# Routing of the first two groups in one step, and the shared expert's first weight split a step sooner

**Trace summary.** How to read it: one execution, slowest core, us unless ns; L and a number is a source line. 1 busy time by engine, 2 the same in 40 slices (tenths; PEclk the granted TensorE clock), 3 DMA queues, 4 the chain that set the end, 5 groups by cost and what they waited for, 6 DMA issues and landing times.

```text
span 482.8 us, 15235 instructions
## 1 busy us (share of the span) xinstructions
PE 400.9 (83%) x4319; PEld 335.1 (69%) x4320; DVE 323.0 (67%) x1212; ACT 324.4 (67%) x672; POOL 318.6 (66%) x394
## 2 busy tenths in 40 slices
PE   4576899999999999979989999999999998990000
PEld 3454687778777777759878888888888887880000
DVE  2467898898888786517766767677777676660522
ACT  2243776666677666229989999999999998990000
POOL 7243777667766777725676777677777767784665
PEclk9995999999999999989999999999999999996555
DMA  7826525263424611444555555655555555633998
GB/s 197 244 67 197 155 76 140 75 158 117 132 78 132 195 52 57 162 135 136 188 184 188 191 196 187 196 190 196 191 196 196 194 194 174 208 120 114 309 378 275
DMA packets 65041, 81.71 MB, mean 169 GB/s; under 512 B 8453, under 2 KB 43657, under 8 KB 65001
## 3 DMA queue, kind: packets, MB, share of 16 engines
q1 hardware_dynamic: 47912, 59.18, 39.1%
q0 software_dynamic: 8640, 17.84, 11.0%
q10 hardware_dynamic: 8448, 4.20, 2.9%
HBM read 33.90 MB, written 24.02 MB: 120 GB/s over the span
## 4 chain that ended last, share of the span: by engine, by line
POOL 25%; PE 22%; issue 22%; DMA 7%; DVE 7%; SPq 4%; ACT 1%; POOLq 1%; DVEq 0%; ACTq 0%
POOL routed_parts L503 16%; PE banks L745 7%; PE banks L727 5%; POOL routed_rows L484 5%; DMA w<-routed_parts 4%; POOL meta L511 2%; PE banks L781 2%; DMA rows<-routed_rows 2%; POOL w L518 2%; PE banks L765 2%; PE banks L893 1%; SPq L348 1%; PE banks L706 1%; PE banks L908 1%; SPq L358 1%
## 5 line engine op out<-in xcount | busy, mean ns | idle before, releaser
L503 POOL DMA_INDIRECT routed_parts<-y,meta x142 | 139.4, 982 | 69.6 <-issue 51.3
L484 POOL DMA_INDIRECT routed_rows<-row,slots x128 | 125.0, 976 | 51.2 <-issue 35.6
L1305 DVE SCALAR_TENSOR_TENSOR h<-h 128x512 f16<-128x512 f32 x142 | 98.8, 696 | 49.6 <-ACT h L659 44.5
L893 PE MATMUL banks<-xT,w 128*128 128x256 f16 x852 | 117.9, 276 | 2.6 <-issue 0.9
L908 PE MATMUL banks<-w_t,h 128*128 128x128 f16 x1704 | 107.0, 219 | 1.2 <-DVE h L1305 1.1
L908 PEld LDWEIGHTS banks<-w_t,h 128*128 128x128 f16 x1704 | 100.9, 98 | 3.3 <-DVE h L1305 1.3
L656 ACT ACTIVATE h<-banks 128x512 f32<-128x512 f32 x142 | 82.9, 584 | 20.7 <-PE banks L893 16.1
L659 ACT ACTIVATE h<-h 128x512 f16<-128x512 f32 x142 | 89.5, 630 | 5.1
L893 PEld LDWEIGHTS banks<-xT,w 128*128 x852 | 74.0, 98 | 18.4 <-issue 6.3
L745 PEld LDWEIGHTS banks<-w_s,h_s 128*128 128x128 f32 x512 | 64.2, 192 | 11.3 <-issue 6.5
L745 PE MATMUL banks<-w_s,h_s 128*128 128x128 f32 x512 | 67.4, 278 | 0.0
(11 more groups left out here) (119 smaller groups left out, 472.3 us busy)
## 6 DMA issues: line engine op xcount, KB each, us to landing
w_t<-w SPq DMA_DIRECT2D x71, 320.0 KB
rows<-routed_rows SPq DMA_DIRECT2D x71, 130.0 KB
w<-routed_parts SPq DMA_DIRECT2D x32, 256.0 KB, 4.8
adj_t<-in_adj SPq DMA_DIRECT2D x16, 256.0 KB
out<-x ACTq DMA_DIRECT2D x16, 256.0 KB, 5.5
routed_parts<-y,meta POOLq DMA_INDIRECT x142
b_in<-in_L_ffn_b1p SPq DMA_DIRECT2D x8, 256.0 KB
w_in<-in_L_ffn_W1p SPq DMA_DIRECT2D x8, 256.0 KB
```

The costliest lines, as they stand in the source:

```text
L484: pool.indirect_dma_start(routed, bass.IndirectOffsetOnAxis(ap=slots[:, g.slot3, r, j:j + 1], axis=0), row[:, g.slot3, j, r, :], None).the ...
L503: pool.indirect_dma_start(parts, bass.IndirectOffsetOnAxis(ap=meta32[:, t2.slot4, a, 1:2], axis=0), y[:, t2.slot, a, :], None).then_inc(s_ ...
L893: mm = pe.matmul(banks[:, 4 + u, v * TILE:(v + 1) * TILE], w16_at(at, 0, a, 2 * u + v), xT[:, t0.slot, b, 0:TILE], start=m == 0, stop=m == 2)
L1305: dve.scalar_tensor_tensor(out=h16[:, t0.slot, 1, u, :], in0=h[:, u, :], scalar=HS, in1=h16[:, t0.slot, 0, u, :], op0=ALU.mult, op1=ALU.su ...
```

**Old kernel.**

| | before |
|---|---|
| median of 3 runs | 485.83 us (483.37 to 485.89) |
| the profiled execution | 484.61 us, span 482.8 us |
| PE, DVE, ACT, POOL busy | 83%, 67%, 67%, 66% of the span |
| first stage: 128 row scatters on POOL (L484) | 125.0 us busy, the first at 32.0 us, the last at 207.0 us |
| idle of POOL before those scatters | 51.2 us, of it 35.6 us issue and 15.6 us on `slots` (11 times) |

**Reference program.**

```python
# 64 graphs of 128 nodes, D = 128, F = 512, 8 experts, 2 of them per token
x = x + (adj @ (layernorm(x) @ weight) + bias)
n = layernorm(x)
shared = gelu(n @ W1s + b1s) @ W2s + b2s
rw = softmax(n @ Wr)
topw, topi = top_k(rw, 2)
topw = topw / sum(topw)
mask = sum(one_hot(topi, 8) * topw)
h = gelu(einsum('bsd,edf->bsef', n, W1p) + b1p)
priv = einsum('bsef,efd->bsed', h, W2p) + b2p
out = x + shared + einsum('bsed,bse->bsd', priv, mask)
```

**Change tried.** On the PE, steps 2 and 3 begin with the graph product of group i-1; both then transpose, route and count group i-2 in the same step (before, only step 2 did). The aggregate of group i follows the count in step 2 and precedes it in step 3. On the DVE, both steps take the graph sum first and interleave routing with the roots. The first weight set (the shared expert's) is centred in step 1 in place of step 2, so its sum and its low half are made in step 2 in place of step 3. The layernorm root of step index 3 goes from POOL to the DVE. The first layernorm's statistics of group 3 are taken in step 1, and the load of `x` for groups 2 and 3 is issued before that of the first weights.

```diff
--- before.py
+++ after.py
@@ -45,8 +45,9 @@
 SPARE = EXPERTS * REGION
 SPARE_TILES = EXPERTS - 1
 PADS = EXPERTS + SPARE_TILES
-WEIGHT_STEPS = (2, 4, 6, 7, 9, 11, 12, 14, 16)
-POOL_ROOTS = 4
+PROMPT_STEPS = (2, 3)
+WEIGHT_STEPS = (1, 4, 6, 7, 9, 11, 12, 14, 16)
+POOL_ROOTS = 3
 ROOT_STEPS = 10
 NEGATIVE_GUESS = float(0x5F3759DF - (1 << 31))
 X_LOADS = ((0, 1), (1, 2), (2, 4), (4, 8), (8, 16))
@@ -316,8 +317,8 @@
             load_constants()
             load_x(1)
             load_adj(Group(1))
+            load_x(2)
             load_weights(0)
-            load_x(2)
             load_adj(Group(2))
             load_b2()
             load_adj(Group(3))
@@ -829,12 +830,20 @@
                 mm.then_inc(s_before, 1)
 
             def step(i, g):
-                if i == 2:
-                    turn_x_group(g[2])
-                    turn_adj(g[0])
-                    router_logits(g[2])
+                if i in PROMPT_STEPS:
                     graph_product(g[1])
-                    count_before(g[2])
+                    if i == PROMPT_STEPS[0]:
+                        turn_x_group(g[2])
+                        turn_adj(g[0])
+                        router_logits(g[2])
+                        count_before(g[2])
+                        aggregate(g[0])
+                    else:
+                        turn_adj(g[0])
+                        turn_x_group(g[2])
+                        router_logits(g[2])
+                        aggregate(g[0])
+                        count_before(g[2])
                 else:
                     up(g[4], 0)
                     graph_product(g[1])
@@ -842,20 +851,19 @@
                         mean_of_wg()
                         shift_router()
                     turn_adj(g[0])
-                    if i != 3:
+                    if i - 1 not in PROMPT_STEPS:
                         count_before(g[3])
                     turn_x_group(g[2])
-                up(g[4], 1)
-                if i == 18:
-                    count_rows()
-                down(g[5], 0)
-                if i != 2:
+                    up(g[4], 1)
+                    if i == 18:
+                        count_rows()
+                    down(g[5], 0)
                     router_logits(g[2])
-                up(g[4], 2)
-                down(g[5], 1)
-                aggregate(g[0])
-                up(g[4], 3)
-                down(g[5], 2)
+                    up(g[4], 2)
+                    down(g[5], 1)
+                    aggregate(g[0])
+                    up(g[4], 3)
+                    down(g[5], 2)
                 if i in WEIGHT_STEPS:
                     shift_weights(WEIGHT_STEPS.index(i))
                 down(g[5], 3)
@@ -1223,31 +1231,61 @@
                 ahead = Group(i + 1) if i + 1 < GROUPS else None
                 k = i + 1
                 add_shared(g[6])
-                stats_of_x(ahead)
-                if i == 2:
+                if i == 1:
+                    stats_of_x(ahead)
                     moments_of_x(ahead)
-                    top_values(g[2])
-                    top_indices(g[2])
-                    logit_gap(g[2])
-                    one_hots(g[2])
-                    both_picks(g[2])
                     add_graph(g[1])
-                    places_of_picks(g[2])
                     stats_of_x2(g[1])
-                    row_numbers(g[2])
-                    router_weights(g[2])
                     moments_of_x2(g[1])
                     variances(k)
+                    stats_of_x(Group(3))
+                    moments_of_x(Group(3))
                     normalize2(g[1])
+                elif i in PROMPT_STEPS:
+                    if i != 2:
+                        stats_of_x(ahead)
+                        moments_of_x(ahead)
+                    add_graph(g[1])
+                    stats_of_x2(g[1])
+                    if i - 1 in WEIGHT_STEPS:
+                        sum_weights(WEIGHT_STEPS.index(i - 1))
+                    moments_of_x2(g[1])
+                    variances(k)
+                    halve_bits(k)
+                    top_values(g[2])
+                    guess_root(k)
+                    top_indices(g[2])
+                    square_root(k, 0)
+                    logit_gap(g[2])
+                    scale_root(k, 0)
+                    one_hots(g[2])
+                    better_root(k, 0)
+                    both_picks(g[2])
+                    square_root(k, 1)
+                    scale_root(k, 1)
+                    if i - 2 in WEIGHT_STEPS[1:]:
+                        w2_low(WEIGHT_STEPS.index(i - 2))
+                    better_root(k, 1)
+                    square_root(k, 2)
+                    scale_root(k, 2)
+                    better_root(k, 2)
+                    if i != 2:
+                        normalize2(g[1])
+                    places_of_picks(g[2])
+                    router_weights(g[2])
+                    row_numbers(g[2])
+                    if i == 2:
+                        normalize2(g[1])
                     add_to_seen(g[2])
                 else:
+                    stats_of_x(ahead)
                     add_graph(g[1])
                     moments_of_x(ahead)
                     stats_of_x2(g[1])
-                    if i != 3:
+                    if i - 1 not in PROMPT_STEPS:
                         places_of_picks(g[3])
                     moments_of_x2(g[1])
-                    if i != 3:
+                    if i - 1 not in PROMPT_STEPS:
                         row_numbers(g[3])
                     variances(k)
                     if i == 0:
```

**Estimate beforehand.** The prediction took the pipeline's filling, the first 45 us with engines waiting on each other, as what counts. Its terms summed to about 3.5 us off the start of step 4, passed whole to the end: 482.3 us, range 478.8 to 485.5.

**Outcome.** Run time went down by 1.6%.

The kernel after took 477.36 us (median of 4 runs, 476.65 to 478.13) against 485.62 us for the kernel before (483.37 to 485.89): a ratio of 0.984, 95% interval 0.9807 to 0.9874, so 8.3 us less, 1.6% by the ratio. The profiled executions differ by 6.4 us (span 482.8 to 476.4 us).

A forecast was written before the change was run, and what follows sets the result against it.

The forecast's parts named there:

- The direction, and the path: Pipeline filling, first 45 us: the PE enters step 4 sooner, and that shift passes whole to last scatter and second stage.
- The sum: Start of step 4 on the PE: all savings less the count's cost, about 3.5 us sooner.
- a wait of 4.29 us for the shared expert's weight: PE idle ahead of its first `up` until the DVE wrote the weight's low half; expected to go.
- The normalisation of group 1: Step 2: with the graph product first and the root on the DVE, some 3 to 4 us sooner than 31.82 us.
- The load of x: The DVE's wait of 5.75 us for `x`: about 1 us of the sooner normalisation should come from this load.
- The count of group 1 before the first `up`: Ahead of step 4, with its chain of picks on the DVE: takes back perhaps 1 us.
- The root on the DVE: Step 2, after 1.75 us of waiting for POOL's root: with the product first, normalisation 3 to 4 us sooner.
- POOL's 7.17 us wait for the places of group 1: On POOL: should go, but counted as nothing, since POOL waits again for later groups.
- The granted clock: PE's clock, 0.50 in 40 to 45 us, stays low longer or drops later: 489 us; slower by over 0.5%, chance 0.10.

**Why the prediction was wrong.**

Two words first. `up` is the shared expert's first product; the first one begins step 4 on the PE. "Ahead" says how much sooner than in the kernel before the graph products of the later steps start (6.8 us for the kernel after).

- **The direction, and the path, held.** The prediction said that the gain lies in how much sooner the PE enters step 4, and that this passes whole to the last scatter and on. In the kernel after it does: the first `up` came 6.7 us sooner, every graph product from step 5 to step 16 by 6.8 us, the last scatter by 6.8 us (207.01 to 200.21 us), and the time from there to the end is 275.8 and 276.2 us. It is no rule: with step 3 alone in its old order the first `up` came 7.6 us sooner, but the later steps only 6.0 us.
- **The sum failed.** It gave 3.5 us off the start of step 4, where the traces show 6.7 us. Its own terms were a wait of 4.29 us for the shared expert's weight that would go, a normalisation of group 1 some 3 to 4 us sooner, and 1 us back for the count of group 1. Together they make 6.3 to 7.3 us. The 3.5 us hold only one of the two savings, as if both lay in the same stretch of time. They lie one behind the other: the sooner normalisation brings the PE sooner to the end of its step 3, and the split takes away the wait that began only there. The traces show each: the aggregate of group 3, with which step 3 ended in the old order, ended 3.35 us sooner (35.17 in place of 38.52 us), the wait of 4.3 us behind it went, and the count with its wait took 0.95 us. That makes the 6.7 us.
- **The main cause** of the measured 8.3 us is therefore twofold. About half is the weight. In the kernel before, the first `up` waited 4.29 us until the DVE had written the weight's low half as next to last piece of its step 3. Putting only the split back to step 2 brought back a wait of 3.31 us, cost 3.3 of the 6.8 us, and gave 481.9 us; the split moved in the kernel before, with nothing else, put the later steps 3.1 us ahead. The other half, 3.5 us with everything but the split, is that steps 2 and 3 run sooner. By the single runs its largest piece is the order of step 2: the product of group 1 runs on the PE at 19.62 us in place of 25.55 us, in time in which the PE waited 4.45 us for group 0's half-precision x, so that the DVE has its graph sum, statistics and variances done early. With the product alone put behind the logits again, the DVE was idle for 5.29 us, 4.9 of the 6.8 us were lost, and the kernel took 481.4 us. That is more than the whole of this half: part of the loss belongs to the DVE's new order, which needs the product early. The earlier load of `x` is in this half too. Its parts were not separated further: the product ahead in the kernel before, the DVE's new order, and the statistics of group 3 in step 1 were never run alone.
- **The normalisation of group 1** was put 3 to 4 us sooner. It came 5.1 us sooner (26.76 in place of 31.82 us), of which 2.44 us reached the start of the aggregate of group 3 (34.03 in place of 36.47 us). The other 0.9 us of the 3.35 us at its end came from the pace: its eight matmuls took 1.14 us in place of 2.05 us.
- **The load of x** was put at about 1 us. With the load put back the first `up` was 0.7 us later and the later steps 1.4 us; the second half of that arose in step 4, at a slower pace of the PE. The wait itself fell from 5.75 to 1.74 us; most of that was no gain, since the graph sum behind it waited for the PE until 13.82 us.
- **The count of group 1 before the first `up`** was put at 1 us of loss at the start of step 4. That size was right: the wait and the count take 0.95 us, and with step 3 in its old order the first `up` starts 0.9 us sooner (35.22 against 36.12 us). But the prediction carried it to the end as a loss. There the same work in step 4 costs more, and the new step 3 all in all gains 0.8 us by the trace; the two times (478.3 and 477.4 us) lie closer than their runs spread.
- **The root on the DVE** was named as part of the cause. No gain of it shows: with that one root back on POOL the kernel took 477.5 us and lay 6.7 us ahead. In step 2 POOL is idle, and its 1.64 us run beside the DVE's routing work; the first `up` even came 0.55 us sooner, and slower matmuls in step 4 took that back. In the kernel before, the DVE stood idle for the 1.75 us of that root because its order gave it nothing else to do.
- **POOL's 7.17 us wait for the places of group 1** was rightly counted as nothing. It fell to 0.99 us, and the idle time before the scatters nevertheless grew from 51.2 to 57.4 us.
- **The granted clock**, the strongest way to a slower kernel, cost no more than before. It reads 0.58, 0.74 and 0.66 in the three windows from 25 to 40 us, where before it read 0.63, 0.50 and 0.84 from 35 to 50 us; over 10 to 45 us it is 0.85 against 0.88, with 25.95 us of PE work in place of 20.88 us. The lengths say the same: the eight graph products and aggregates from the aggregate of step 0 up to the product of step 4 took 14.3 us in place of 15.6 us.

The single losses (3.3, 4.9, 1.4, 0.8 and 0.1 us) make 10.5 us and not 6.8: each was taken from the full change, where the parts rest on each other. The smaller ones are also mixed with the pace of the PE in the first 45 us, which differed between kernels even where their order was the same: the aggregate that starts near 16 us took 2.08 us in the kernel after and 1.16 us with only the root put back. The profiled shift of 6.8 us (6.4 us by span) is also smaller than the 8.3 us of the medians; beside the kernel before of the later runs, 484.5 and 484.7 us, the same kernel's 477.36 us would be 7.1 to 7.4 us less. The rest is the spread of the runs, for which no cause was sought.

**What to carry to other kernels.**

While a software pipeline fills, ask of each engine in each step which wait ends last, and add up savings that lie behind one another; only savings in the same stretch hide each other. A one-off piece of work that the first full step needs belongs in an earlier step with idle time. A product whose inputs stand ready belongs ahead of work whose inputs don't, and its consumer's order has to fit: with the DVE's order turned and the product left behind, 4.9 of 6.8 us were lost (the product turned alone was not tried). A shift of the steady steps that is the same in every step, here to 0.1 us, tells where in the kernel a change works, which the total time can't; from one trace of each kernel it doesn't tell how far it varies.

**What the runs showed of the hardware.**

The PE's matmuls run at one of two paces, about a factor of 1.8 apart for the eight of a graph product: 2.07 to 2.08 us or 1.16 us. Where the pace changed within the eight, the length lay between (1.81 us at 38.02 us in the kernel after: the three `up` matmuls at 36.12 us took 1.44 us, the three at 40.56 us 0.81 us). The slow one also occurs where the window's granted clock reads 1.00, as at 25.55 us in the kernel before (2.07 us), 5.2 us ahead of the same eight in 1.16 us. With the product behind the logits the column reads 1.00 in every window from 15 to 40 us, and the products at 23.52 and 33.66 us took 2.07 and 2.08 us. The column is thus no full account of the pace early in the span, and the lengths of the matmuls have to be read beside it. The Trainium skill, page "TensorE: Matmul & The Clock Gate", section "What's actually happening", calls the throttled clock the default state, which activity releases, with levels of 1.2 and 2.4 GHz; the two paces agree in kind, their ratio of 1.8 being a little below 2.

The order in which loads are issued on one queue moved their landing further than their start: with the three weight loads behind it, the `x` load started 1.5 us sooner and was waited for until 10.85 us in place of 13.63 us, 2.8 us sooner. The Trainium skill, page "DMA: Bandwidth & Descriptors", section "Queues, rings and completion order", says that each DMA engine takes the descriptors of a ring in ring order; the 2.8 us agree with that. The landing varies for the same order of the loads up to there. Behind the weights, the DVE could start on that `x` at 13.63, 14.93 and 14.99 us in three kernels; ahead of them, at 10.85, 11.01, 11.20 and 11.77 us in four, and at 9.20 us without a wait in a fifth. The two orders don't overlap.
